# Splitting the experts' weights into halves one phase earlier, by way of DRAM

### What does this kernel compute?

```python
x = x + L1_xattn(layernorm(x), ctx, ctx, Wq, bq, Wk, bk, Wv, bv, Wo, bo)   # 16 heads, 64 context tokens
x = x + L1_ffn(layernorm(x), sg_w, su_w, sd_w, router_w, routing_bias, wg, wu, wd)

def L1_ffn(x, ...):                      # E = 8 experts, top 2, inner width 512
    shared = silu(xt @ sg_w.T) * (xt @ su_w.T) @ sd_w.T
    probs = sigmoid(xt @ router_w.T + routing_bias)
    topk_p, topk_idx = top_k(probs, 2)
    topk_p = topk_p / sum(topk_p)
    w[token, topk_idx] = topk_p
    h = silu(einsum('th,eih->tei', xt, wg)) * einsum('th,eih->tei', xt, wu)
    y = einsum('tei,ehi->teh', h, wd)
    return shared + einsum('te,teh->th', w, y)
```

### What does the change do?

The nine sets are split during the second cross-attention instead. Each of the 27 matrices is loaded in float32 into columns of the linear-weight tile wh that this phase no longer reads, split by ScalarE and VectorE into columns of wl, and its two halves are stored to a new DRAM tensor. Loads, high halves, low halves and stores are placed every 11 slots of the phase, 27 times. The experts' phase loads the finished halves with nine DMAs at its start, straight into sh and wall, and holds no staging tile and no split.

```diff
     with ExitStack() as es:
         tensors(nc, es, r)
         r.x1_keys = nc.dram_tensor("x1_keys", (P, B, NP_, P), F16, kind="Internal").ap()
+        r.halves = nc.dram_tensor("mo_halves", (E_ + 1, P, 2, 3, NW), F16, kind="Internal").ap()
         r.x1_queries = nc.dram_tensor("x1_queries", (2, 2, P, NC, T), F16, kind="Internal").ap()
         with ExitStack() as es1:
             linear_weights(nc, es1, r)
...
           "AV": (49, 53, 55, 57), "OT": (54, 56, 58, 58), "TO": (65, 68, 70, 73), "Y": (70, 70, 70, 71), "YS": (62, 66), "YT": (78, 78),
           "OUT": (85, 85), "RES": (78, 85), "BIAS": 80}
 CROSS1_PERIOD = 40
+WEIGHTS = {"LOAD": 32, "HIGH": 42, "LOW": 47, "STORE": 54}
+WEIGHTS_PERIOD = 11
 
 
 def cross1_phase(nc, r, d, nb=B):
...
         (st_ready, exp_done, av_done, ot_ready, to_done, rec_ready, y_ready, ysplit_ready, yt_done, yh_ready, out_done, out_read, x_ready) = (
             sem(n) for n in ("st_ready", "exp_done", "av_done", "ot_ready", "to_done", "rec_ready", "y_ready", "ysplit_ready", "yt_done", "yh_ready", "out_done",
                              "out_read", "x_ready"))
+        w_loaded, w_stored = [sem(f"w_loaded{i}") for i in range(2)], [sem(f"w_stored{i}") for i in range(2)]
+        w_high, w_low = sem("w_high"), sem("w_low")
+        wstage = [r.wh[:, c, 0:2 * NW].bitcast(F32) for c in range(2)]
+        whalf = [r.wl[:, c, 0:2 * NW].rearrange("p (q w) -> p q w", q=2) for c in range(2)]
         place, K = CROSS1, CROSS1_PERIOD
         START = min(min(v) if isinstance(v, tuple) else v for v in place.values())
         END = (nb - 1) * K + max(max(v) if isinstance(v, tuple) else v for v in place.values()) + 1
...
             at = place[kind] if isinstance(place[kind], tuple) else (place[kind],)
             return [(b, i) for i, offset in enumerate(at) for b, rest in (divmod(t - offset, K),)
                     if rest == 0 and (AHEAD if kind in FRONT else 0) <= b < nb]
+
+        def weights_due(t, kind):
+
+            n, rest = divmod(t - WEIGHTS[kind], WEIGHTS_PERIOD)
+            return [n] if rest == 0 and 0 <= n < 3 * (E_ + 1) else []
 
         PE_ORDER = ("MAIN", "MAX", "XT", "Q", "MT", "AV", "TO", "YT", "OUT")
         RINGS = ((("MAX", "MAIN"), (2, 4)), (("XT", "Q", "MT", "YT"), (0, 1)), (("AV", "TO", "OUT"), (6, 7)))
...
                         at = 64 * par + 48 + q
                         sp.dma_start(qs[at:at + 1, b % 2], mhl[q * H + par * NP_:q * H + (par + 1) * NP_, :]).then_inc(rows_in, 16)
 
+            def load_weights(u):
+                s, n = divmod(u, 3)
+                if u >= 2:
+                    sp.wait_ge(w_low, u - 1)
+                sp.dma_start(wstage[u % 2].rearrange("p (c n) -> p c n", c=NI if n == 2 else NC),
+                             d[("m_gate", "m_up", "m_down")[n]][s].rearrange("(c p) n -> p c n", p=P)).then_inc(w_loaded[u % 2], 16)
+
+            def store_weights(u):
+                s, n = divmod(u, 3)
+                sp.wait_ge(w_low, u + 1)
+                sp.dma_start(r.halves[s][:, :, n, :], whalf[u % 2]).then_inc(w_stored[u % 2], 16)
+
             for t in range(START, END):
                 for b, _ in due(t, "ROWS"):
                     rows(b)
...
                         stack(1)
                     elif b >= AHEAD:
                         stack(b)
+                for u in weights_due(t, "STORE"):
+                    store_weights(u)
+                for u in weights_due(t, "LOAD"):
+                    load_weights(u)
+            for i in range(2):
+                sp.wait_ge(w_stored[i], 16 * len(range(i, 3 * (E_ + 1), 2)))
 
         @block.gpsimd
         def _(pool):
...
                 if b:
                     act.wait_ge(out_done, 2 * b)
                 act.activation(yhl[:, :, c, :], banks(r, bank["YT", b, c]).bitcast(F16).rearrange("p (q t) -> p q t", q=2), ACT.Copy).then_inc(yh_ready, 1)
+
+            def high_weights(u):
+                act.wait_ge(w_loaded[u % 2], 16 * (u // 2 + 1))
+                if u >= 2:
+                    act.wait_ge(w_stored[u % 2], 16 * (u // 2))
+                act.activation(whalf[u % 2][:, 0, :], wstage[u % 2], ACT.Copy, scale=WS).then_inc(w_high, 1)
 
             act.wait_ge(w_in, 16 * 4)
             act.activation(ctxh[:], ctx32[:], ACT.Copy).then_inc(ctxh_ready, 1)
...
                     products(b, g)
                 for b, c in due(t, "YT"):
                     turned_y(b, c)
+                for u in weights_due(t, "HIGH"):
+                    high_weights(u)
 
         @block.vector
         def _(ve):
...
                                                        in0=banks(r, 6, 2)[rows, s * P:(s + 1) * P].rearrange("p (i e) -> p i e", e=DH), scalar=1.0 / WS,
                                                        in1=bv_row[rows, par * P:(par + 1) * P].rearrange("p (i e) -> p i e", e=DH), op0=ALU.mult, op1=ALU.add)
                 last.then_inc(v_ready, 1)
+
+            def low_weights(u):
+                ve.wait_ge(w_high, u + 1)
+                ve.scalar_tensor_tensor(out=whalf[u % 2][:, 1, :], in0=wstage[u % 2], scalar=WS, in1=whalf[u % 2][:, 0, :],
+                                        op0=ALU.mult, op1=ALU.subtract).then_inc(w_low, 1)
 
             for t in range(START, END):
                 for b, j in due(t, "MAX"):
...
                     statistics(b, j)
                 for b, _ in due(t, "APPLY"):
                     apply(b)
+                for u in weights_due(t, "LOW"):
+                    low_weights(u)
 
         @block.tensor
         def _(pe):
...
 SHARED = {"GU": (11, 12, 41, 45), "SQ": (22, 33, 48, 50), "H": (26, 42, 49, 56), "HH": (38, 47, 48, 62), "HL": (43, 50, 66, 70), "PROJ": (64, 66),
           "UPD": (77, 97)}
 SHARED_PERIOD = 42
-SPLIT = {"LOAD": (-105, -83, -71), "WHI": (-58, -42, -34), "WLO": (-42, -28, -19)}
-SPLIT_PERIOD = 35
 FIRST = 6
 
 
...
         norm = Norm(nc, es, tag, r)
         wall = sb("wall", [P, E * EW], F16)
         sh = sb("sh", [P, 2, 3, NW], F16)
-        stage = sb("stage", [P, 3, NW])
         xw = sb("xw", [P, 3, NJ, 2 * ROW], F16)
         xt = sb("xt", [P, 4, 2, NC * T], F16)
         sg, h = sb("sg", [P, 2, FI]), sb("h", [P, 2, FI])
...
         hb, lb = hh, hl
         yb = wall[:, 0:8 * 4 * BT].bitcast(F32).rearrange("p (b k c) -> p b k c", k=2, c=BT)
 
-        (rw_in, bias_in, w_hi, w_lo, rw_hi, rw_lo, consts, made) = (
-            sem(n) for n in ("rw_in", "bias_in", "w_hi", "w_lo", "rw_hi", "rw_lo", "consts", "made"))
-        w_in = [sem(f"w_in{n}") for n in range(3)]
+        (rw_in, bias_in, sh_in, wall_in, rw_hi, rw_lo, consts, made) = (
+            sem(n) for n in ("rw_in", "bias_in", "sh_in", "wall_in", "rw_hi", "rw_lo", "consts", "made"))
         (hi_ready, lo_ready, turned, xt_ready, lg_done, lg_ready, pr_ready) = (
             sem(n) for n in ("hi_ready", "lo_ready", "turned", "xt_ready", "lg_done", "lg_ready", "pr_ready"))
         (member_ready, rank_done, place_ready, slot_ready, step, gu_done, sg_ready, h_ready, hh_ready, hl_ready, dn_done, x_done) = (
...
         GU = ((2, 3), (4, 5))
         DN = 6
         NK = NBLK
-        part_of = lambda s, p: sh[:, p].rearrange("p n w -> p (n w)") if s == 0 else wall[:, (s - 1) * EW + p * 3 * NW:(s - 1) * EW + (p + 1) * 3 * NW]
         xt_view = lambda b, p: xt[:, b % 4, p].rearrange("p (c t) -> p c t", c=NC)
         half_bank = lambda bank: banks(r, bank).bitcast(F16)
 
-        tables_of = {kind: (at if isinstance(at, tuple) else (at,), K, n) for table, K, n in ((ROUTE, ROUTE_PERIOD, nb), (SHARED, SHARED_PERIOD, FIRST),
-                                                                                             (SPLIT, SPLIT_PERIOD, E + 1)) for kind, at in table.items()}
+        tables_of = {kind: (at if isinstance(at, tuple) else (at,), K, n) for table, K, n in ((ROUTE, ROUTE_PERIOD, nb), (SHARED, SHARED_PERIOD, FIRST)) for kind, at in table.items()}
         TABLES = ROUTE["SLOTS"] + ROUTE_PERIOD * (nb - 1) + 1
         START = min(min(at) for at, _, _ in tables_of.values())
         END = max(TABLES, max(max(at) + K * (n - 1) for at, K, n in tables_of.values())) + 1
...
 
         @block.sync
         def _(sp):
-            def load_weights(s, n):
-                c = NI if n == 2 else NC
-                if s:
-                    sp.wait_ge(w_lo, 3 * (s - 1) + n + 1)
-                sp.dma_start(stage[:, n, :].rearrange("p (c n) -> p c n", c=c),
-                             d[("m_gate", "m_up", "m_down")[n]][s].rearrange("(c p) n -> p c n", p=P)).then_inc(w_in[n], 16)
-
             sp.dma_start(w32[:], d["m_router"].rearrange("(c p) n -> p c n", p=P)).then_inc(rw_in, 16)
             sp.dma_start(bias[:], d["m_bias"].partition_broadcast(P)).then_inc(bias_in, 16)
-            for t in range(START, END):
-                for s, n in due(t, "LOAD"):
-                    load_weights(s, n)
-
```

(23 more changed lines are left out.)

### What does the profiler show before the change?

The page is one execution under the profiler, slowest core; times in us unless marked ns, Lnnn a source line. Parts: engine busy times, 40 slices in busy tenths (PEclk is TensorE's granted clock), DMA queues, the critical chain, the costliest instruction groups (busy, mean ns, idle before and its releaser), DMA issues. The chain is left out here.

```text
span 2121.9 us, 35485 instructions
## 1 busy us (share of the span) xinstructions
PE 1672.9 (79%) x12050; PEld 844.4 (40%) x12066; DVE 1297.3 (61%) x3528; ACT 1117.4 (53%) x1534; POOL 981.2 (46%) x987
## 2 busy tenths in 40 slices
PE   4888888888688887467777777477747778999997
PEld 2122222222245465123333333344424445666664
DVE  2767777777157897246666664444438884445445
ACT  2366766666446797245555554155526643444442
POOL 3144554541347630456777776255435871222222
PEclk9799999999889999668999987799977999999999
DMA  4432234330040000333333330322213442323216
GB/s 103 65 67 51 45 61 71 56 51 1 2 127 1 1 1 5 50 51 54 54 52 53 53 54 12 85 53 53 53 52 133 139 136 64 65 65 63 63 44 248
DMA packets 153058, 130.25 MB, mean 61 GB/s; under 512 B 69820, under 2 KB 137532, under 8 KB 152732
## 3 DMA queue, kind: packets, MB, share of 16 engines
q1 hardware_dynamic: 146404, 109.75, 25.9%
q0 software_dynamic: 6480, 18.23, 2.4%
HBM read 69.94 MB, written 47.55 MB: 55 GB/s over the span
## 5 line engine op out<-in xcount | busy, mean ns | idle before, releaser
L653 ACT ACTIVATE at_pexp<-ps 128x1024 f32<-128x1024 f32 (+3 forms) x480 | 385.6, 825 | 185.0 <-PE ps L890 183.7
L714 DVE TENSOR_REDUCE at_mx<-ps 128x1 f32<-128x512 f32 x512 | 324.3, 684 | 142.2 <-PE ps L897 140.1
L897 PE MATMUL ps<-at_ks,at_qs 48*128 48x512 f16 (+3 forms) x1024 | 286.0, 354 | 97.1 <-DVE at_mx L714 41.8
L890 PE MATMUL ps<-at_qs,at_ks 50*128 50x512 f16 (+4 forms) x1024 | 250.5, 342 | 21.1 <-DMA at_qs<-at_mhl 16.2
L950 PE MATMUL ps<-at_pexp,at_vaug 128*32 128x512 f32 (+4 forms) x2048 | 223.3, 529 | 11.2 <-issue 11.1
L161 PE MATMUL ps<-mo_wall,mo_xw 128*128 x852 | 197.5, 382 | 8.4 <-DMA mo_xw<-mo_xs 8.3
L2310 POOL DMA_INDIRECT mo_yd<-mo_xn,mo_idu x71 | 68.1, 959 | 259.0 <-DVE mo_xn L2565 250.7
L716 DVE CUSTOM_DVE_ANT_0 at_junk<-ps,at_lmask 128x192 bf16<-128x192 f32 x384 | 115.7, 353 | 80.9 <-PE ps L897 79.6
L897 PEld LDWEIGHTS ps<-at_ks,at_qs 48*128 48x128 f16 x1024 | 75.8, 97 | 209.5 <-DVE at_mx L714 122.4
L890 PEld LDWEIGHTS ps<-at_qs,at_ks 50*128 50x128 f16 x1024 | 70.1, 98 | 168.4 <-issue 95.0
L2370 ACT ACTIVATE mo_sg<-ps 128x512 f32<-128x512 f32 x71 | 42.4, 597 | 170.3 <-PE ps L161 170.3
(11 more groups left out here) (395 smaller groups left out, 3867.0 us busy)
## 6 DMA issues: line engine op xcount, KB each, us to landing
at_qs<-at_scratch SPq DMA_DIRECT2D x96, 128.0 KB, 7.1
at_ks<-at_scratch SPq DMA_DIRECT2D x96, 128.0 KB, 7.6
at_scratch<-at_qkh SPq DMA_DIRECT2D x64, 128.0 KB, 1.8
at_scratch<-at_qkl SPq DMA_DIRECT2D x64, 128.0 KB, 1.8
mo_wall<-mo_yd SPq DMA_DIRECT2D x16, 512.0 KB, 9.5
x_qs<-x_queries SPq DMA_DIRECT2D x48, 128.0 KB
mo_stage<-in_m_gate SPq DMA_DIRECT2D x9, 512.0 KB, 3.9
mo_stage<-in_m_up SPq DMA_DIRECT2D x9, 512.0 KB, 3.9
```

Source lines behind the costliest of these rows:

```text
L653: last = act.activation(columns(pexp[:, U % 2, hh], at, n, stride, width), columns(banks(r, ST[S % 2], 2), at, n, stride, width), ACT.Exp, ...
L714: last = ve.reduce_max(out, score, AX.X)
L890: return nc.tensor.matmul(banks(r, ST[(b * K + k) % 2], 2)[:, piece.at:piece.at + piece.n], ks[rows, b % 2, h // 2, piece.idx * P:(piece.i ...
L897: return nc.tensor.matmul(banks(r, MX[i % 2])[:, piece.at:piece.at + piece.n], qs[rows, (n // 2) % 2, h // 2, piece.idx * P:(piece.idx + 1 ...
```

### What were the times without the change?

| | |
|---|---|
| time, median of 3 runs | 2125.11 us (2122.58 to 2126.64) |
| profiled execution: its own time | 2124.0 us |
| profiled execution: its span | 2121.9 us |
| busy PE (TensorE) | 1672.9 us, 79% |
| busy DVE (VectorE) | 1297.3 us, 61% |
| busy ACT (ScalarE) | 1117.4 us, 53% |
| busy POOL (GpSimd) | 981.2 us, 46% |
| DMA, hardware queue | 109.75 MB, 25.9% of 16 engines' span |

### Faster or slower?

Change in run time: +2.5%.

The changed kernel takes 2177.87 us (median of 4, 2169.78 to 2182.15) against 2123.85 us before (median of four, the three runs above and one more): a ratio of 1.0252, 95% interval 1.0232 to 1.0272. It is 54 us slower where 8 us were forecast. Both parts of the sum were larger than forecast, and the loss by far more.

A forecast was written before the change was run, and what follows sets the result against it. The prediction took the routing's chain of waits through all engines and the order of the cross-attention's streams as limits: 25 us lost less 17 us gained, 8 us slower than about 2125, less one for slack, 2132 us, range 2107 to 2153.

The forecast's parts named there:

- Both parts of the sum: Routing gain of 17 us from loads and splits taken out; cross-attention loss of 25 us from those added.
- The step on the rows' delay: Cross-attention, sync queue: a store awaiting a low half delays the score rows, 3.5 us in six batches, 21 us.
- The step that gave 4 us to "splits and loads in the way elsewhere": Cross-attention: beyond the rows' delay, added splits and loads on half-idle engines cost only 4 us.
- The gain in the routing: Routing: 19 us of staged-weight wait and splits leave the chain, some returns as other waits, 17 us gained.
- The rival: Routing shrinks by 25 us, TensorE's other waits half absorb the rows' delay (12 us), 2112 us; faster had chance 0.33.

### Why was the prediction wrong?

The places were right: gain in the routing, loss in the cross-attention. The direction was right too, though it was given a chance of only 0.52. The sizes were not. The forecast was 2132 us, 8 us slower, from 17 us of gain and 25 us of loss, with 2153 as its upper end; the kernel takes 2177.87 us, 54 us slower.

**The main cause.** The added loads, splits (a high half on ScalarE, a low half on VectorE) and stores stand in streams that run in order, ahead of small work that the next batch needs. The chief case is the rows of the maxima, four transfers of 8 KB in each of eight batches, which the matmuls of the scores wait for; in the profiled executions the cross-attention grew from 228.7 to 314.2 us while the routing shrank from 178.8 to 149.5 us. Three contributions to the 85 us are shown by runs:

- *Rows behind stores that wait for a low half.* With only the rows of the maxima moved ahead of them on the sync queue, the changed kernel took 2152.28 us (1.27% over the kernel before instead of 2.52%), and the cross-attention 34 us less.
- *Small transfers behind bulk ones on one queue.* The 54 transfers of 512 KB alone, added to the kernel before on the sync queue, cost 1.62% (2161.50 us); issued by ScalarE on its own queue, the same transfers cost 0.13%, not to be told from nothing (2128.87 us, at most 0.37% by the interval). So 28 MB more were nearly free as such, and their place was not. On the sync queue the rows were issued 22.3 us late in all, because it was still issuing the bulk or waiting to, and from the end of their issue to the scores it took another 15.0 us more than before; with ScalarE issuing the bulk they were never late in issue, and the scores followed as soon as before in seven of eight batches. How much of the second part is the separate queue, and how much the other moments at which the bulk went out, was not separated.
- *Splits in front of the batch's own work.* Both halves alone, without any transfer, cost 1.43% (2157.13 us), the low halves on VectorE alone 1.25% (2151.51 us).

The parts aren't additive: separately the splits and the transfers lengthened the phase by 31.1 and 32.7 us, together by 85.5 us. Tied to each other they wait on one another, as the timeline of one batch shows: the store for the low half, that for the residual and for a high half, the high half for a load that the sync queue issued late. That this ring makes up all of the 22 us between the sum and the whole is not shown.

**The step on the rows' delay** was right in mechanism: it had a store that waits for a low half behind the residual stand ahead of the rows on the sync queue, and this was found. It was under-sized. It had 3.5 us for six batches, 21 us. The rows were in fact issued 2.0 to 5.5 us late in seven batches, 30.4 us in all, and TensorE's wait for them grew from 10.0 to 57.0 us, 47 us over eight batches. What was missed is that the queue doesn't come to the rows with one store only. It stands waiting in front of the save of the queries, and the loads and stores placed behind the save go out in a burst once it is released (two stores and two loads of 512 KB between 1510.67 and 1513.58 us in the trace after). The loads are then issued late. ScalarE stood 8.26 us in front of a high half for one of them; the turned outputs behind it, the output, the residual, the low half, the store and at last the rows all moved back with it.

**The step that gave 4 us to "splits and loads in the way elsewhere"** failed outright. The forecast called the engines half idle and put the cost in the order alone. With the splits alone added to the kernel before, the phase was 31 us longer, although 28 and 33 us of added work went to engines that had been idle for more than half of 228.7 us. The chain of a batch passes through VectorE, GpSimd and ScalarE in turn, and a 1.22 us instruction just ahead of its link delays the batch. Where it met GpSimd, one of the two became longer: with the low halves alone, three of 27 took 2.95 to 3.38 us (one of them 2.96 us, starting inside a GpSimd subtraction), GpSimd's cast of the inputs took 2.15 us on average instead of 1.04, and GpSimd's 91 instructions were busy 113.5 us in all instead of 96.6.

**The lower clock** was no term of the sum. The cross-attention's 1192 matmuls were busy 179.0 us after, 159.4 before, at a granted clock of 0.76 instead of 0.86; the output's matmuls took 421 ns in the median instead of 273. Behind the 9 us wait that ended at 1518.30 us the granted clock was 0.50 of full speed, the 1.2 GHz level, from 1518 to 1521 us. These 20 us are a quarter of the phase's 85, on top of the waits. TensorE's idle time in the phase had grown by 66 us. The other runs go the same way: 17 us more idle and 7 us more busy with the low halves alone, 24 and 8 with the transfers on the sync queue, 36 and 15 with the rows moved ahead, and with the transfers on ScalarE's queue 1 us more idle and no slower matmuls. That the waits lowered the clock is read from these pairs; no run held the waits and changed the clock.

**The gain in the routing**, which no longer loads and splits weights, was under-sized: 17 us were taken, 29 measured (178.8 to 149.5 us, and 149.5 and 150.6 in the two other runs that load finished halves). The sum took only those splits that stood in the chain of waits. With 39.3 us of VectorE's (140.5 to 101.2) and 26.5 us of ScalarE's busy time (99.3 to 72.8) gone from the stage, the chain moved over to other links, and these also came sooner: its first statistics began 3.4 us after the stage's first load instead of 8.8 us, and GpSimd's scatters took 65.9 us in all instead of 72.0. Which of these gave how much of the 12 us was not taken apart.

**The rival** that the forecast named, the routing shrinking by 25 us with the rows' delay half absorbed, was right on the routing and wrong on the delay, which was not absorbed but grew.

What stays open: with the rows first, three buffers instead of two and loads 11 slots earlier, the kernel took 2141.12 us, still 0.59% over the kernel before. The cross-attention was 270.3 us, 41.6 over before. The splits' 31 us and what is left of the queue (TensorE still waited 23.5 us for the rows) are the likely owners. That the full change with its transfers on another queue would come out ahead was not tried.

The Trainium skill, SBUF — State Buffer, section "Who interferes with whom", says that a VectorE instruction with two inputs in SBUF contends with a GpSimd instruction that reads SBUF, and that the one that starts second is blocked until the first is done. The trace of the low halves alone agrees: the one that began 0.25 us into a GpSimd instruction of 2.12 us would by that end at 1463.60 + 2.12 + 1.22 = 1466.94 us, and ended at 1466.81.

The Trainium skill, DMA: Bandwidth & Descriptors, section "Issuing engines are not separate DMA queues", says that issuing DMAs from several engines saves only the sequencer's time to issue them. For the loads' own speed the runs bear that out: they landed in 5.0 to 7.3 us in the median from ScalarE's queue and in 6.0 to 6.6 us from the sync queue; the stores landed in 3.8 us instead of 5.9. For the kernel the move was worth 1.5% of the time, and a good part of that is such time: the sync queue, issuing the bulk or waiting to, came to the rows 22.3 us late in all. The same page, section "Queues, rings and completion order", says that each DMA engine takes turns between the queues that have work for it. The wait for the rows, 45.6 us with the bulk on their own queue and 13.1 us with it on another, fits that, but the moment of the bulk had changed as well, and in the one batch where a bulk load was issued 0.61 us ahead of the rows they landed late there too.

### What carries over to other kernels?

Before moving work into a stage where the engines look half idle, ask for each added instruction what stands right behind it in its engine's or queue's stream, and whether that is a link of the stage's chain: a store that waits for a computation must not stand ahead of a small transfer that the next batch needs. Let another engine issue bulk prefetches and stores than the one that issues the small transfers that compute waits for. And count a new wait of TensorE for more than its length: here 66 us of added waits came with 20 us of slower matmuls.

### What did the runs show of the hardware?

- 54 transfers of 512 KB added to a stage of 229 us cost 33 us when the sync queue issued them ahead of small ones, and nothing measurable when ScalarE did, with a DMA share of 0.66 instead of 0.28.
- The sync queue took 0.4 to 2.7 us to issue one of them, 0.6 us most often. Small transfers behind them were issued up to 5.9 us late, and the matmul that reads them started 1.3 to 4.8 us after the end of their issue instead of 1.3 to 1.5.
- VectorE's multiply-and-subtract of 128x1024 elements with both inputs in SBUF took 1.22 us alone and 2.96 us when it started inside a GpSimd subtraction; GpSimd's cast went from 1.04 to 1.97 us when it started inside such an instruction. With 27 of them added to VectorE, GpSimd's unchanged 91 instructions were busy 17 us longer.
- The same 1192 matmuls had a granted clock of 0.76 over the stage instead of 0.86 when the waits between them were 66 us longer: 20 us more of busy time.
